# Graph attention, layer 1: the negative part of the elu as a second ScalarE operation

**Profiler page.** The page is one execution under the profiler, slowest core; times in us unless marked ns, Lnnn a source line. Parts: engine busy times, 40 slices in busy tenths (PEclk is TensorE's granted clock), DMA queues, the critical chain, the costliest instruction groups (busy, mean ns, idle before and its releaser), DMA issues.

```text
span 1989.3 us, 34845 instructions
## 1 busy us (share of the span) xinstructions
PE 1318.6 (66%) x7776; PEld 1007.8 (51%) x7776; DVE 1465.0 (74%) x4865; ACT 1087.0 (55%) x2973; POOL 1124.5 (57%) x1056
## 2 busy tenths in 40 slices
PE   7777457787777777665555134333443399999998
PEld 3565345555555555444343134333333277777776
DVE  8788679999999999565555455555555378888887
ACT  0677438888888777533333211111111089999998
POOL 2355565555555654377777677777777533333332
PEclk9888779999999999855555566666666699999999
DMA  4577434444444444111111133333333456656653
GB/s 127 233 289 295 161 100 148 138 138 132 152 143 134 136 134 134 49 45 44 45 44 45 47 63 59 54 61 61 59 58 56 93 166 201 204 192 204 202 197 124
DMA packets 137304, 246.89 MB, mean 124 GB/s; under 512 B 36203, under 2 KB 50284, under 8 KB 134319
## 3 DMA queue, kind: packets, MB, share of 16 engines
q1 hardware_dynamic: 97262, 195.39, 28.8%
q0 software_dynamic: 40000, 51.04, 12.5%
HBM read 118.15 MB, written 123.17 MB: 121 GB/s over the span
## 4 chain that ended last, share of the span: by engine, by line
PE 27%; DVE 21%; issue 21%; POOL 20%; DMA 7%; ACT 3%; POOLq 1%; DVEq 0%; ACTq 0%; SPq 0%
PE pb L1604 9%; PE pb L1597 9%; POOL xs_room L838 6%; POOL agg_tab L852 5%; POOL x_tab L795 4%; DMA meta_tab<-row_stage,move_idx 4%; DVE a_stat L958 3%; DVE ar L951 2%; POOL g L785 2%; PE pb L1578 2%; PE pb L1590 2%; DVE ar L953 2%; DVE msg L1053 2%; DVE hid_room L1063 2%; PE pb L1384 2%
## 5 line engine op out<-in xcount | busy, mean ns | idle before, releaser
L1578 PE MATMUL pb<-hot,same 128*128 128x128 f32 x800 | 153.6, 380 | 283.7 <-DVE hot L1311 252.4
L738 POOL DMA_INDIRECT xin<-in_x_dram,slots_a x200 | 212.1, 1061 | 209.2 <-issue 181.4
L1578 PEld LDWEIGHTS pb<-hot,same 128*128 128x128 f32 x800 | 149.1, 292 | 287.9 <-issue 287.9
L838 POOL DMA_INDIRECT xs_room<-x_tab,slots_d x200 | 197.2, 986 | 63.0 <-issue 60.0
L1604 PE MATMUL pb<-w2m,hid_room 128*128 128x128 f32 x1568 | 191.2, 275 | 0.8 <-DVE ar L1347 0.8
L1597 PE MATMUL pb<-agg,w1m 128*128 128x512 f32 x392 | 186.3, 598 | 1.5 <-ACT agg L1884 1.5
L1872 ACT COPY xs_room<-pb 128x512 f32<-128x512 f32 x25 | 14.6, 585 | 310.6 <-PE pb L1578 310.6
L1604 PEld LDWEIGHTS pb<-w2m,hid_room 128*128 128x128 f32 x1568 | 182.9, 192 | 1.5 <-DVE ar L1347 1.0
L852 POOL DMA_INDIRECT agg_tab<-xs_room,e_rows x100 | 157.7, 1577 | 39.0 <-issue 29.9
L711 POOL DMA_INDIRECT meta_tab<-row_stage,move_idx x100 | 97.9, 979 | 124.1 <-DVE move_idx L1000 59.1
L1660 ACT ACTIVATE ar<-ar,a_bias,a_rstd 128x128 f32<-128x128 f32 x392 | 161.9, 491 | 0.0
(11 more groups left out here) (241 smaller groups left out, 3701.5 us busy)
## 6 DMA issues: line engine op xcount, KB each, us to landing
g_tab<-same SPq DMA_DIRECT2D x23, 1105.0 KB
agg_tab<-same SPq DMA_DIRECT2D x29, 872.0 KB
ax<-in_x_dram SPq DMA_DIRECT2D x98, 256.0 KB, 3.1
x_tab<-ar SPq DMA_DIRECT2D x98, 256.0 KB, 2.2
ar<-agg_tab SPq DMA_DIRECT2D x98, 256.0 KB, 2.9
out_dram<-xin SPq DMA_DIRECT2D x98, 256.0 KB, 2.4
ax<-x_tab SPq DMA_DIRECT2D x50, 256.0 KB, 2.7
ae<-x_tab SPq DMA_DIRECT2D x48, 256.0 KB, 2.7
```

The lines of the kernel that those rows point to most:

```text
L738: gp.indirect_dma_start(out=rows[:, k, j], out_offset=None, in_=x, in_offset=bass.IndirectOffsetOnAxis(ap=slots_a[:, k, j, c:c + 1], axis= ...
L838: gp.indirect_dma_start(out=rows[:, k, j], out_offset=None, in_=x1_tab, in_offset=bass.IndirectOffsetOnAxis(ap=slots_d[:, k, j, c:c + 1], ...
L1578: last = te.matmul(pb[k][0:P, j * D:(j + 1) * D], same4[:, k, i, j * P:(j + 1) * P], msg2[:, 0, i, 0:D], start=(i == 0), stop=(i == U - 1))
```

**Old kernel.**

| what | before |
|---|---|
| time, median of 3 runs | 1992.54 us (1991.11 to 1995.9) |
| profiled execution, its own time | 1991.41 us |
| span of its profile | 1989.3 us |
| VectorE (DVE) busy over the span | 1465.0 us (74%) |
| TensorE (PE) busy | 1318.6 us (66%) |
| ScalarE (ACT) busy | 1087.0 us (55%) |
| one turn of layer 1, between two groups of statistics (L958) in the chain of waits, 453.47 and 475.75 us | 22.28 us |

**Computes.**

```python
h = x @ W                                   # per head
score = s_src[src] + s_dst[dst]
edge_e = jnp.exp(-jax.nn.leaky_relu(score, ALPHA))
rowsum = segment_sum(edge_e, src)
msg = segment_sum(edge_e[:, None] * h[dst], src)
h_prime = msg / (rowsum[:, None] + EPS)
return jax.nn.elu(h_prime)                  # concatenated over the heads, then @ W2
```

**Change tried.** After its Exp, ScalarE runs a second operation on the same tile, Relu of (1 - exp(h)), which is the negative of min(exp(h), 1) - 1. VectorE's tensor_scalar with min and add is gone, and its last operation subtracts that tile from max(h, 0) where it added. The second ScalarE operation waits for the first by a semaphore.

```diff
             def elu(turn, j):
                 dve.wait_ge(hex_ready, turn * U + (j + 1))
-                v.tensor_scalar(hex_[:, j % 2], hex_[:, j % 2], 1.0, -1.0, ALU.min, ALU.add).then_inc(helu_half, 1)
-                dve.wait_ge(helu_half, turn * U + (j + 1))
-                v.scalar_tensor_tensor(hex_[:, j % 2], hp[:, j % 2], 0.0, hex_[:, j % 2], ALU.max, ALU.add).then_inc(helu_ready, 1)
+                v.scalar_tensor_tensor(hex_[:, j % 2], hp[:, j % 2], 0.0, hex_[:, j % 2], ALU.max, ALU.subtract).then_inc(helu_ready, 1)
...
             def exp_h(turn, j):
                 act.wait_ge(hp_ready, turn * U + (j + 1))
-                a.activation(hex_[:, j % 2], hp[:, j % 2], ACT.Exp).then_inc(hex_ready, 1)
+                a.activation(hex_[:, j % 2], hp[:, j % 2], ACT.Exp).then_inc(hexp_done, 1)
+                act.wait_ge(hexp_done, turn * U + (j + 1))
+                a.activation(hex_[:, j % 2], hex_[:, j % 2], ACT.Relu, bias=ones[:, 0:1], scale=-1.0).then_inc(hex_ready, 1)
```

More of the change, by code:

```diff
@@ L272, in build_gnn @@
         hex_ready = sem("hex_ready")
-        helu_half = sem("helu_half")
+        hexp_done = sem("hexp_done")
         helu_ready = sem("helu_ready")
```

**Outcome.** Change in run time: +0.68%.

| | before | after |
|---|---|---|
| time, median | 1994.18 us (1991.11 to 1995.9) | 2008.54 us (2007.65 to 2009.27) |
| ratio | | 1.0068, 95% interval 1.005 to 1.0087 |
| profiled execution, its own time | 1991.41 us | 2009.27 us |
| span of its profile | 1989.3 us | 2007.3 us |
| VectorE busy over the span | 1465.0 us | 1427.1 us |

The change made the kernel 14 us slower. VectorE lost 38 us of work, ScalarE gained 64 us.

The account below looks back on a forecast made before the run. VectorE was taken to bound layer 1, with the load moving to ScalarE. ScalarE's walk gave +0.7 us a turn, taken as +0.5; 24 turns make +12 us, so 2004 us, range 1984 to 2016.

Parts of the forecast that it names:

- That VectorE bounds the kernel: Layer 1, 500 to 600 us: VectorE busy 96.4 of 100 us, and 21.5 us of a 22.3 us turn.
- That the load moves to the second engine, and 20.7 us of work with 1.7 us of waiting make 22.4 us: ScalarE, a layer 1 turn: second passes add 2.5 us, giving 20.7; the 1.7 us wait for scores stays.
- The walk along one turn: Along ScalarE in layer 1: its waits absorb part of each new 0.62 us, leaving +0.7 us a turn.
- third Exp to the scores: ScalarE, from a turn's third elu Exp to the scores: the new operation adds 0.15 us.
- scores to the next turn's first Exp: ScalarE, up to the next turn's first elu Exp: 0.62 less a wait of 0.46 adds 0.16 us.
- first to second Exp: ScalarE, up to a turn's second elu Exp: 0.62 less a wait of 0.40 adds 0.22 us.
- second to third Exp: ScalarE, up to a turn's third elu Exp: 0.62 less a wait of 0.47 adds 0.15 us.
- as VectorE has room again: Layer 1 turn: with room on VectorE, the walk's +0.7 us is taken as +0.5 us.
- The Relu's length: ScalarE's second pass over 512 columns in the elu: as long as the Exp, 0.62 us.
- The way to the other side: Layer 1: if ScalarE's remaining 4 us a turn are all usable, turns fall about 1 us; kernel 1968 us.

Follow-up runs that it names:

- the run with room: The changed kernel with 7 of ScalarE's 16 normalising operations left out in every turn, both elu operations kept on ScalarE; 2005.53 us, ratio 1.0038.

**Why the prediction was right, and where it wasn't.**

Predicted were 2004 us (1984 to 2016) and slower with a chance of 0.63, from +0.5 us a turn; measured are 2008.5 us and +0.52 us a turn at full clock (22.28 to 22.80). The direction, the size and the place were right. One of the reasons left out a second limit, and the size comes in part from errors that cancel.

**The main cause.** The Relu of 0.72 us stands four times a turn in ScalarE's order, between the elu's Exp and all that VectorE waits for next, and it costs more than the removal of the VectorE operation gives back: 1.48 against 0.96 us a turn. The runs take it apart, in us of a turn at full clock:

| step | turn | difference |
|---|---|---|
| the kernel before | 22.28 | |
| without the VectorE operation, nothing put in its place | 21.32 | -0.96 |
| with a Relu of the same size behind ScalarE's Exp, its result used by nobody | 22.48 | +1.16 |
| with the Relu's result awaited: the change | 22.80 | +0.32 |

**That VectorE bounds the kernel** was right, as far as it goes. It worked 21.5 of 22.28 us, and 1.88 us less work of it gave back 0.96 us. Then other chains are next: at 21.32 us the profile's chain of waits runs for the most part through GpSimd's gathers and scatters. The Trainium skill (Perfetto Trace Analysis, Identifying the Most-Contended Engine) says to start with the engine of the highest occupancy; the trace agrees for the first 0.96 us, and the rest of the relief brought nothing.

**That the load moves to the second engine, and 20.7 us of work with 1.7 us of waiting make 22.4 us**, was right for the changed kernel as it stands, but left out a second limit right behind it. ScalarE works 20.6 us a turn there and still waits about 1.66 us for the scores, and the profile's chain of waits, which ran mostly along VectorE before (56%), runs mostly along ScalarE (57%). But its occupied time isn't what holds the turn by itself. With as much other work taken off ScalarE as the Relus put on it (18.35 us a turn), the turn was still 22.56 us, and the chain passed back and forth between the two engines. With the same Relus, unread, put where ScalarE waits anyway, it worked 20.25 us and the turn was 21.80 us; there they take up the wait for the scores (from 1.7 to 0.2 us a turn), so this run by itself fits the sum of work and waiting too. What the sum doesn't have is the loop: Exp, Relu, then VectorE's last operation and the dense Exp that VectorE's sums need, then the sums and the division, then the next Exp. That such a loop holds the turn at 22.56 us is read from the waits of the run with room. Which of its hand-overs binds no run shows: with the dense Exp moved ahead of the elu, VectorE's wait for it was gone and the turn grew to 24.3 us. When ScalarE had room (other operations of it left out), putting the unread Relu behind the Exp cost 0.54 us and waiting for it 0.70 us. When ScalarE was full, waiting cost 0.32 us, so the 0.32 us in the table isn't its price by itself.

**The walk along one turn**, in which each of ScalarE's waits took up a part of the new operation, came out in three of four parts. From turns of the usual length, before (start us, us):

```profile
604.40 0.31 ACT L1716 ACTIVATE msg<-lr 127x8 f32<-127x8 f32 x2 [1.74 <-DVE lr L1079]
...
611.48 0.63 ACT L1726 ACTIVATE hid_room<-hid_room 128x512 f32<-128x512 f32 x1 [0.46 <-DVE hid_room L1063]
...
616.25 0.62 ACT L1726 ACTIVATE hid_room<-hid_room 128x512 f32<-128x512 f32 x1
...
617.50 0.65 ACT L1721 COPY agg<-pb 128x260 f32<-128x260 f32 x2 [0.34 <-PE pb L1475]
...
621.76 0.62 ACT L1726 ACTIVATE hid_room<-hid_room 128x512 f32<-128x512 f32 x1
...
626.68 0.31 ACT L1716 ACTIVATE msg<-lr 127x8 f32<-127x8 f32 x2 [1.73 <-DVE lr L1079]
```

After, the scores' Exp starts at 593.95, the elu's at 601.32, 606.33 and 611.79, the scores' at 616.88 and the next turn's first elu at 623.97 us.

| part of the turn | predicted | before | after | measured |
|---|---|---|---|---|
| third Exp to the scores | +0.15 | 4.92 | 5.09 | +0.17 |
| scores to the next turn's first Exp | +0.16 | 7.08 | 7.37 and 7.09 | +0.15 |
| first to second Exp | +0.22 | 4.77 | 5.01 | +0.24 |
| second to third Exp | +0.15 | 5.51 | 5.46 | -0.05 |
| sum | +0.68 | 22.28 | 22.79 | +0.51 |

The 0.2 us taken off the sum "as VectorE has room again" were right in size, but not for that reason: the difference lies in the last part. There ScalarE waited twice before, 0.34 us for the sums (the row of 617.50) and 0.47 us for the transposes, and the prediction counted the second wait alone. Both waits are gone after, and together they are longer than the Relu. The +0.15 of the second part is the mean of two alternating turns, +0.29 and +0.01 us. And each part was worked out with a Relu of 0.62 us; with the 0.72 us that it takes, the same working gives 0.1 us more for each part, so that the sum came out near the measured one is partly luck.

**The Relu's length** was taken as the Exp's 0.62 us and is 0.72 us. An unread Relu that waits for nothing took 0.706 us, so the semaphore isn't the main reason. The Trainium skill (ScalarE: Activation LUTs, What ACT_TABLE_LOAD costs) gives an operation with a bias read from a tile about 93 ns more than one with an immediate bias. An estimate by its figures is 0.61 us for the Exp and 0.71 us for the Relu, and the rows agree; no run here had the same operation with either bias.

**The way to the other side**, a kernel of 1968 us if ScalarE's 4 us of waiting could all be used, has the right size for the wrong condition: 1968.6 us was measured, but with nothing put on ScalarE at all. With the load put into its waits the turn was 21.80 us. So about half of the gain (0.48 of 0.96 us a turn) would have been there, for work that VectorE doesn't wait for.

Not settled is the split of the 1.16 us that the unread Relu costs: put behind the Exp with other work left out, it costs 0.54 us for its place, and that work on top 0.62 us; put into ScalarE's waits, it costs 0.48 us for its load, and the place behind the Exp on top 0.68 us. The two are not independent. Nor is it settled what the place delays: behind the unread Relu stand the dense Exp, for which VectorE waits, and the copy of the sums, whose last row goes by DMA into the next tile. With the unread Relu behind the Exp that transfer is the largest single part of the chain of waits, 16.6%.

**What to carry to other kernels.**

When work is moved from a full engine to one that is 80% busy, look not only at the room but at the place: what does the other engine run behind it in its order, and who waits for that? In a loop in which two engines hand tiles to each other, an operation put between the hand-overs can cost a good part of its length each time (here 1.48 us a turn for four of 0.72 us), and taking other work off the same engine needn't give it back: leaving out seven operations of ScalarE took the turn from 22.80 to 22.56 us here, but from 24.3 to 22.7 us when the dense Exp stood ahead of the elu. Before the move, measure what the relief is worth with nothing put in its place (0.96 of 1.88 us here); if that is less than the new operation costs, the move can't pay.

**What the runs showed of the hardware.**

In the two stretches shown here TensorE's granted clock fell to the lower level (0.50 of full speed, 1.2 of 2.4 GHz) after a gap in its work. Some of the slower kernels had turns with the lower clock more often: of the turns that start between 300 and 640 us none of 16 in the kernel before, six of 15 in the changed kernel with ScalarE relieved, 13 of 14 with the dense Exp ahead of the elu. One of them, in the changed kernel (windows; PE, PEld, DVE, ACT, POOL, clock):

```profile
646.00:648.00 2.00, 0.26 (x4) 0.04 (x1) 1.34 (x3) 1.74 (x7) 1.70 (x2) 1.00 0.84 287
648.00:650.00 2.00, 1.98 (x9) 1.51 (x10) 1.32 (x2) 1.95 (x7) 1.02 (x2) 0.87 0.80 277
650.00:652.00 2.00, 2.00 (x5) 0.92 (x5) 1.90 (x6) 2.00 (x5) 0.00 (x0) 0.50 0.17 53
```

TensorE worked 0.26 of 2 us, and then stood at half clock from about 649.5 to 652.9 us; that turn took 23.99 us. But a turn at 0.92 of the clock in the mean can also cost nothing: in the changed kernel the turns of 22.65 us are found at 1.00 and at 0.92, and with the dense Exp ahead those of 24.11 us at 1.00 and at 0.93.

With the unread Relus put into ScalarE's waits, one turn took 30.12 us. ScalarE waited 3.73 us in it for GpSimd's scatter to free a buffer, TensorE stood idle for 4.58 us behind it, and the clock was 0.50 for the 12 us after:

```profile
656.00:660.00 4.00, 0.22 (x1) 0.23 (x2) 1.37 (x3) 2.94 (x10) 0.00 (x0) 0.88 0.06 23
660.00:672.00 12.00, 12.00 (x44) 10.02 (x45) 7.97 (x27) 7.41 (x23) 8.49 (x8) 0.50 0.28 82
```
